# The shared feed-forward of a gated attention and mixture-of-experts block, made transposed

### What is the reference?

```python
x = x + tanh(g_xattn) * attention(layernorm(x), ctx, Wq, Wkv_expand, Wout)
xf = layernorm(x).reshape(-1, 512)
weights, idx = top_k(softmax(xf @ gate_w.T), 2)
h = einsum('td,eid->eti', xf, w1)
g = silu(h) * einsum('td,eid->eti', xf, w3)
eo = einsum('eti,edi->etd', g, w2)
y = einsum('etd,te->td', eo, one_hot(idx) weighted by weights)
z = silu(xf @ ws1.T) * (xf @ ws3.T) @ ws2.T
x = x + tanh(g_ffn) * (y + z)
```

### Which lines change?

Before, for each tile of 128 tokens, the tokens' transposed rows (`x2T`) are the loaded side and the shared weights move, 512 columns (both halves of the hidden layer) in twelve matmuls. The gated values come out with tokens on the partitions (`gg`, in SBUF), so TensorE transposes them in two pieces of 128x128 (`turn_g`), and ScalarE and VectorE split the transposed copy from PSUM into `gT`. After, 128 columns of a weight are the loaded side and 256 tokens move: a `hidden` call makes one half of the inner width for two tiles, in 2 x 12 matmuls of 256 columns. The result is transposed already. The gated product is written back into its own PSUM bank, and `gated_hi` and `gated_lo` split it into `gT`. So the bank is held until `gated_lo`, and `down` waits for both parts of a pair of tiles. The second tile's `turn_x2` moves to the end of the iteration before, ahead of the last `project_out`, as `hidden` needs two tiles from its start; the router runs in one piece of four tiles; banks, and in the last attention and last feed-forward the order of `down`, `base`, `rows_hot`, `send_lists` and `hidden`, are changed.

```diff
-            def hidden(f, i):
-                split_done(f + 1, "x2", i)
-                if i >= 2:
-                    pe.wait_ge(g_ready, 4 * f + i - 1)
-                product(mm_bank[i % 2][:, :], [(lambda h, c=c: x2T[:, h, c, i * P:(i + 1) * P],
-                                                lambda h, c=c: shared_w(h, c)) for c in range(DC)]).then_inc(h_mm, 1)
-
-            def turn_g(f, i):
-                pe.wait_ge(g_ready, 4 * f + i + 1)
-                turn_tile(f + 1, "g", i)
+            def hidden(f, k):
+
+                at, part = k // 2 * 2 * P, k % 2
+                split_done(f + 1, "x2", k // 2 * 2 + 1)
+                if k >= 2 and not (isinstance(f, int) and f == B - 1):
+                    pe.wait_ge(g_lo, 4 * f + k - 1)
+                for n in range(2):
+                    rows_of = slice(n * INTER + part * P, n * INTER + (part + 1) * P)
+                    last = product(hidden_bank(f, k)[:, n * 2 * P:(n + 1) * 2 * P],
+                                   [(lambda h, c=c: shared_w(h, c)[:, rows_of],
+                                     lambda h, c=c: x2T[:, h, c, at:at + 2 * P]) for c in range(DC)])
+                last.then_inc(h_mm, 1)
 
             def down(f, i):
-                split_done(f + 1, "g", i)
+                pe.wait_ge(g_lo, 4 * f + i // 2 * 2 + 2)
...
@@ TensorE, feed_forward
-                turn_x2(f, 1)
                 hidden(f, 0)
                 scores(c, 3)
                 turn_x2(f, 2)
+                turn_x2(f, 3)
                 hidden(f, 1)
-                turn_x2(f, 3)
-                turn_g(f, 0)
-                router(0, 2)
+                split_done(c, "x2", 3)
+                router(f, 0, 4).then_inc(lg_mm, 1)
                 hidden(f, 2)
-                split_done(c, "x2", 3)
-                router(2, 4).then_inc(lg_mm, 1)
                 turn_x(c, 0)
-                turn_g(f, 1)
-                down(f, 0)
                 hidden(f, 3)
                 turn_x(c, 1)
-                turn_g(f, 2)
+                down(f, 0)
+                turn_x(c, 2)
                 down(f, 1)
-                turn_x(c, 2)
-                turn_g(f, 3)
+                turn_x(c, 3)
                 down(f, 2)
-                turn_x(c, 3)
                 count_pairs(f)
                 down(f, 3)
@@ VectorE
-                V.scalar_tensor_tensor(out=gg[:, i, :], in0=uu[:, s, :], scalar=0.5 * S_G / (S_LN * S_W) ** 2,
-                                       in1=mm_bank[s][:, INTER:2 * INTER], op0=ALU.mult,
+                V.scalar_tensor_tensor(out=h[:, 0:INTER], in0=uu[:, s, :], scalar=0.5 * S_G / (S_LN * S_W) ** 2,
+                                       in1=h[:, INTER:2 * INTER], op0=ALU.mult,
                                        op1=ALU.mult).then_inc(g_ready, 1)
+
+            def gated_lo(b, k):
+
+                dve.wait_ge(g_hi, 4 * b + k + 1)
+                lo(g_turned(k, 1), g_of(b, k), g_turned(k, 0)).then_inc(g_lo, 1)
...
@@ VectorE, iteration
                 x1_and_statistics(b, 2)
                 turn_lo(b + 1, "x2", 0)
+                turn_lo(b + 1, "x2", 1)
                 head_max(b + 1, 2)
                 make_x1(b, 3)
@@ VectorE, last_feed_forward
                 last_place(f)
+                rows_hot()
                 hidden(f, 1)
-                base(f - 1, 1)
-                rows_hot()
                 blocks_hot()
@@ TensorE, iteration
                         turn_x2(b, 0)
+                        turn_x2(b, 1)
```

More of the change, by code:

```diff
@@ L295, in w_home @@
             return arena16[:, at:at + HALF // 2], arena16[:, at + HALF:at + HALF + HALF // 2]
[L297 to L299 removed]
+        LAST_TURNS = (*((B - 1, "p", i) for i in range(2 * PER)), *((B, "x2", i) for i in range(PER)))
         def turn_no(b, kind, i):
@@ L314, in turn_no @@
             else:
-                at = {"x2": range(PER), "g": range(PER, 3 * PER, 2), "x": range(PER + 1, 3 * PER, 2),
-                      "p": range(3 * PER, 5 * PER)}[kind][i]
-                start = 4 * PER + 5 * PER * (b - 1)
+                at = {"x2": range(PER), "x": range(PER, 2 * PER), "p": range(2 * PER, 4 * PER)}[kind][i]
+                start = 4 * PER + 4 * PER * (b - 1)
             return start + at + 1, turn_bank[at % 2]
@@ L334, in down_bank, with hidden_bank, attend_bank, logits_bank @@
                 return mm_bank[2 + i % 2]
-            return (score_bank[1], mm_bank[2], mm_bank[3], mm_bank[2])[i] if f == B - 2 else mm_bank[3 - i % 2]
+            if f == B - 2:
+                return (score_bank[1], mm_bank[2], mm_bank[3], mm_bank[0])[i]
+            return (mm_bank[2], mm_bank[1], mm_bank[3], mm_bank[2])[i]
+        def hidden_bank(f, k):
+            if isinstance(f, int) and f == B - 1 and k >= 2:
+                return turn_bank[k - 2]
+            return mm_bank[k % 2]
+        def attend_bank(b, g):
+            return score_bank[g] if isinstance(b, int) and b == B - 1 and g < 2 else mm_bank[g]
+        def logits_bank(f):
+            return score_bank[0] if isinstance(f, int) and f == B - 1 else mm_bank[3]
+        def g_turned(k, h):
+            return gT[:, k // 2 * 2:k // 2 * 2 + 2, h, k % 2, :]
+        def g_of(f, k):
+            return hidden_bank(f, k)[:, 0:INTER].rearrange("p (i t) -> p i t", i=2)
         def out_bank(b, i):
@@ L810, in split_half, with send_lists @@
                 hi(whi[:, cols], raw[:, cols], S_W).then_inc(w_hi, 1)
-            def send_lists():
+            def send_lists(g0, g1):
                 act.wait_ge(sent_step, 3)
-                for g in range(2 * PER):
+                for g in range(g0, g1):
                     act.wait_ge(row_hot, g + 1)
@@ L845, in feed_forward @@
                 turn_hi(c, "x", 0)
-                turn_hi(c, "g", 1)
                 router_exp(f)
                 norm1(f + 2, 1)
+                gated_hi(f, 2)
                 norm1(f + 2, 2)
                 tanh_h(f, 3)
[L851 to L858, removed]
+                turn_hi(c, "x", 1)
+                norm1(f + 2, 3)
+                gated_hi(f, 3)
+                turn_hi(c, "x", 2)
+                image_scale(2 * c - 1)
+                turn_hi(c, "x", 3)
                 fill_k(f + 2)
             def last_attention(b, f):
-                turn_hi(b, "x2", 1)
                 tanh_h(f, 0)
@@ L893, in last_feed_forward @@
                 turn_hi(c, "x2", 3)
-                turn_hi(f, "g", 2)
-                turn_hi(f, "g", 3)
+                gated_hi(f, 0)
                 router_exp(f)
                 tanh_h(f, 1)
+                send_lists(0, 2)
                 tanh_h(f, 2)
-                send_lists()
+                send_lists(2, 2 * PER)
+                got0_high()
+                gated_hi(f, 1)
                 tanh_h(f, 3)
-                got0_high()
-                for i in range(PER):
-                    turn_hi(c, "g", i)
+                gated_hi(f, 2)
+                gated_hi(f, 3)
             def probabilities_hi(b, i):
@@ L1741, in down @@
                         pe.wait_ge(base_ready, 4 * f + i - 1)
[L1742 to L1745, removed]
+                elif f == B - 2 and i == 3:
+                    pe.wait_ge(g_lo, 4 * (B - 1) + 1)
+                elif f == B - 1:
+                    if i == 0:
+                        pe.wait_ge(base_ready, 4 * (B - 2) + 2)
+                    if i >= 2:
+                        pe.wait_ge(base_ready, 4 * (B - 2) + 2 * i - 1)
                 product(down_bank(f, i)[:, :], [(lambda h, c=c: gT[:, i, h, c, :],
@@ L1763, in count_pairs, with place_lists @@
                 last.then_inc(pos_mm, 1)
-            def place_lists():
+            def place_lists(g0, g1):
                 pe.wait_ge(base_ready, 4 * (B - 2) + 1)
-                for g in range(2 * PER):
+                for g in range(g0, g1):
                     pe.wait_ge(hots, 2 * g + 2)
@@ L1772, in place_lists @@
                                             in_block[:, g, :], send[:, :, g, :], start=g == 0, stop=g == 2 * PER - 1)
-                last.then_inc(lists_mm, 1)
+                if g1 == 2 * PER:
+                    last.then_inc(lists_mm, 1)
             def find_entries():
@@ L1822, in project_out @@
             def project_out(b, i, order):
+                if isinstance(b, int) and b == B - 1 and i >= 2:
+                    pe.wait_ge(g_lo, 4 * (B - 2) + i + 1)
                 for n, g in enumerate(order):
```

130 lines of the change are left out of this document (62 added, 68 removed).

### Where does the old version spend its time?

The page is one execution under the profiler, slowest core; times in us unless marked ns, Lnnn a source line. Parts: engine busy times, 40 slices in busy tenths (PEclk is TensorE's granted clock), DMA queues, the critical chain, the costliest instruction groups (busy, mean ns, idle before and its releaser), DMA issues.

```text
span 445.1 us, 8477 instructions
## 1 busy us (share of the span) xinstructions
PE 411.5 (92%) x2837; PEld 230.1 (52%) x2838; DVE 306.5 (69%) x664; ACT 239.6 (54%) x432; POOL 229.3 (52%) x207
## 2 busy tenths in 40 slices
PE   7989888999999999998988899999999999999980
PEld 7565445555545555455553455555555555555540
DVE  5988998889588895899879899744444444444430
ACT  3797785676646766856334358644343434344330
POOL 5019435637356772589443326565645556555422
PEclk9999999999999999999999999999999999999996
DMA  8940001607006066075344789575665756565543
GB/s 296 420 183 2 1 8 64 237 2 235 5 1 237 1 211 242 1 273 164 129 145 131 219 308 244 94 134 111 121 124 106 125 112 115 107 124 122 80 66 47
DMA packets 20769, 59.52 MB, mean 134 GB/s; under 512 B 3521, under 2 KB 3521, under 8 KB 20354
## 3 DMA queue, kind: packets, MB, share of 16 engines
q0 software_dynamic: 9504, 20.55, 25.4%
q1 hardware_dynamic: 11234, 38.56, 24.7%
HBM read 35.93 MB, written 23.17 MB: 133 GB/s over the span
## 4 chain that ended last, share of the span: by engine, by line
PE 64%; DVE 16%; ACT 6%; POOL 6%; issue 4%; DMA 1%; POOLq 0%; DVEq 0%; ACTq 0%
PE bank L1675 49%; PE bank L1680 10%; DVE arena L1067 4%; PE bank L1817 2%; POOL GT L620 2%; ACT arena L710 2%; POOL arena L595 2%; DVE mv L1103 2%; ACT arena L758 1%; DVE xn L1157 1%; PE bank L1828 1%; PE bank L1805 1%; ACT rows L818 1%; DVE x_sb L1286 1%; POOL ln L561 1%
## 5 line engine op out<-in xcount | busy, mean ns | idle before, releaser
L1675 PE MATMUL bank<-arena,GT 128*128 x468 | 107.4, 379 | 0.0
L694 POOL DMA_INDIRECT out<-rows,entry x39 | 62.1, 1592 | 66.6 <-issue 33.1
L1675 PE MATMUL bank<-arena,gT 128*128 (+1 forms) x336 | 80.2, 375 | 2.5 <-DVE x_sb L1286 1.3
L1675 PEld LDWEIGHTS bank<-arena,GT 128*128 128x128 f16 x468 | 45.8, 98 | 46.5
L710 ACT ACTIVATE arena<-bank 128x512 f16<-128x512 f32 (+1 forms) x88 | 48.3, 587 | 21.6 <-PE bank L1675 11.4
L671 POOL DMA_INDIRECT rows<-xrows,entry x39 | 38.9, 997 | 31.5 <-PE bank L1680 11.0
L1675 PEld LDWEIGHTS bank<-arena,gT 128*128 128x128 f16 x336 | 32.5, 98 | 38.7 <-issue 3.2
L1067 DVE SCALAR_TENSOR_TENSOR arena<-bank,arena 128x512 f16<-128x512 f32 (+1 forms) x72 | 44.5, 664 | 10.8 <-ACT arena L710 10.6
L1066 DVE TENSOR_TENSOR gT<-bank,gT 128x256 f16<-128x256 f32 x55 | 23.2, 421 | 40.0 <-ACT gT L710 40.0
L1041 ACT ACTIVATE rows<-bank,weight 128x512 f32<-128x512 f32 x38 | 26.1, 687 | 38.0 <-PE bank L1675 38.0
L1631 DVE SCALAR_TENSOR_TENSOR uu<-th,bank 128x256 f32<-128x256 f32 x39 | 16.4, 421 | 43.3 <-ACT th L1008 42.8
(11 more groups left out here) (177 smaller groups left out, 670.3 us busy)
## 6 DMA issues: line engine op xcount, KB each, us to landing
x_sb<-in_experts SPq DMA_DIRECT2D x9, 768.0 KB, 5.0
rows<-in_experts SPq DMA_DIRECT2D x6, 768.0 KB, 6.2
xrows<-xn SPq DMA_DIRECT2D x16, 256.0 KB, 5.2
out<-x_sb SPq DMA_DIRECT2D x16, 256.0 KB, 4.9
image<-GT SPq DMA_DIRECT2D x5, 768.0 KB, 4.2
arena<-image SPq DMA_DIRECT2D x10, 384.0 KB, 4.0
x_sb<-in_x SPq DMA_DIRECT2D x1, 2048.0 KB, 16.9
x_sb<-in_x SPq DMA_DIRECT2D x2, 512.0 KB, 4.1
```

Source lines behind the costliest of these rows:

```text
L694: nc.gpsimd.indirect_dma_start(out=out, out_offset=bass.IndirectOffsetOnAxis(ap=entry[:, 1, j:j + 1], axis=0), in_=Y[:, j % RING, :], in_o ...
L1675: last = nc.tensor.matmul(dst, a, b, start=n == 0, stop=n == len(steps) - 1)
```

### How long did it take before?

| what | value |
|---|---|
| median of three timed runs | 449.94 us |
| the profiled execution's own time | 446.82 us |
| its span in the profile | 445.1 us |
| TensorE matmul busy (PE) | 411.5 us, 92% |
| VectorE busy (DVE) | 306.5 us, 69% |
| ScalarE busy (ACT) | 239.6 us, 54% |
| GpSimd busy (POOL) | 229.3 us, 52% |
| mean granted TensorE clock | 0.992 |

### What happened to the run time?

The edit hardly moved the run time (-0.29%).

The changed kernel takes 448.39 us (median of 21 runs, 446.61 to 454.56), the kernel before 449.91 us (21 runs beside them, 448.28 to 451.69). The ratio of the two is 0.9971, with an interval of 0.9958 to 0.9983: 1.3 us faster, between 0.8 and 1.9. The forecast was 3.5 us. The profiled execution of the changed kernel is one of two slow ones, with a time of its own of 454.54 us, 6 us over the median, and its last attention is longer than in the other profiles.

The account below looks back on a forecast made before the run. TensorE was taken to bound the shared feed-forward stages, VectorE being busier in the last. Savings of 1.0 us in each of two iterations and 0.5 to 1.5 us in the last feed-forward made about 3.5 of 449.94: 446.5 us, range 440.5 to 451.5.

Parts of the forecast that it names:

- Each full iteration saves 1.0 us: Iterations 1 and 2, with the shared feed-forward: 1.0 us saved in each, from less TensorE work and a wait gone.
- 0.8 us of transposes: TensorE in each full iteration: transposes of gated values removed, 0.4 us for two tiles, 0.8 us an iteration.
- a wait of 0.48 us gone: TensorE in an iteration: the 0.48 us wait ahead of the last but one transpose of gated values goes.
- 0.5 us of a longer wait back: Iterations: third tile's normalised rows come about 0.5 us later, so TensorE waits about 0.9 us for them, not 0.34.
- The last attention gives nothing either way: Last attention: one or two transposes go, but banks are held until VectorE, running behind, has split them; no net change.
- The last feed-forward saves 0.5 to 1.5 us: Last feed-forward: one-hot rows and ScalarE's scaling start about 1.5 us earlier, VectorE gives back half or more; 0.5 to 1.5 us saved.
- the expert part stays: Expert part behind the last feed-forward: claimed to stay as it was.
- the reason forecast: Last feed-forward: one-hot rows, and ScalarE's 4.78 us of scaling behind them, start about 1.5 us earlier.
- The strongest way to the other side: Third and fourth hidden products: longer-held banks make TensorE wait 1 to 2 us each, lists 2 us later; about 455 us.

### Why was the prediction right and wrong?

The forecast was 446.5 us, 3.5 us faster. Measured were 448.39 us against 449.91, a ratio of 0.9971 (0.9958 to 0.9983), so about 1.3 us faster. The main cause: the change saves 2.2 us in the two full iterations; the hand-ordered last attention, put at nothing, gives 1.35 us of it back in new waits; and the last feed-forward, put at 0.5 to 1.5 us saved, saves nothing that can be seen, as a hidden product in it ran at half clock in each of seven profiles, 1.4 to 1.7 us longer.

1. *Each full iteration saves 1.0 us.* Right in size, and in part by luck. The two iterations take 109.1 to 109.2 us in each of eight profiles with the iterations as changed, against 111.3 and 111.4 before: 1.1 us each. The terms given for it, 0.8 us of transposes and a wait of 0.48 us gone, 0.5 us of a longer wait back, add up to 0.8 us and not to 1.0. TensorE bounds the iterations and lost 1.27 us of busy time in each (53.28 to 52.00), more than the 0.8 us. The wait of 0.48 us, ahead of the last pair of gated transposes, went. The wait for the third tile's normalised rows, forecast to grow from 0.34 to 0.9 us, grew to 0.7. A new wait of 1.1 to 1.2 us for VectorE's last low half, ahead of the third down product, wasn't foreseen; others went, so the idle time stayed between 2.2 and 2.8 us. With 1.55 us of TensorE time put back in short dummy transposes, an iteration grew by 0.40 and 0.60 us alone, as the rest fell into idle time, and stayed 0.6 to 0.7 us under the kernel before. So about half of the gain is order and not the transposes.

2. *The last attention gives nothing either way.* This step failed. In three profiles at full clock it took 38.1 us instead of 36.8: 1.35 us lost. TensorE's idle time grew by 1.54 us there, in two waits. The router for four tiles needs the fourth tile's low half, which VectorE made behind a sum over heads of 1.21 us, and TensorE stood 1.19 us there, where it hadn't waited at all before. The wait for the third tile's normalised rows grew from 0.34 to 0.70 us, which the forecast counted in the iterations and left out here. The forecast priced the held banks and not the data that a pair needs. With the low half made ahead of the sum, the router's wait fell to nothing, but waits of 0.42 and 0.18 us for held banks came up behind it: the stage took 37.7 us, 0.9 us over the kernel before, and the kernel 446.73 us, against 447.21 for the change as it stands beside it, a difference within the intervals. So the order of the low half is worth 0.45 us, and the rest is the later rows and the banks. With the change in the two full iterations alone, the stage took 36.75 and 36.76 us, as before. The clock can double this loss: of five profiles with the wait of 1.2 us, the product behind it took 4.36 and 4.18 us in two (granted clock 0.62 over the first of them, so mostly 1.2 GHz and for the rest 2.4 GHz) and 2.78 us in three. Those two stages came to 41.7 and 44.8 us, and not through this product alone: ScalarE also stood 0.95 and 2.33 us for something that the profile doesn't name, and in the longer one the clock fell again (mean 0.92 of the stage).

   The Trainium skill, "TensorE: Matmul & The Clock Gate", part 1, says that TensorE has a low and a high clock and that the gate follows how busy the engine has been. Two of these five profiles agree with a fall behind a new wait and three do not, so the wait alone doesn't decide it.

3. *The last feed-forward saves 0.5 to 1.5 us, and the expert part stays.* This failed too. Together the two take 224.4 to 225.8 us in seven profiles of the changed last stage, and 225.2 us in the second profile of the kernel before (223.6 us in the first). VectorE's chain from the positions to the lists is shorter, 9.2 to 9.4 us instead of 10.1, but not for the reason forecast: with the one-hot rows put back behind the hidden part it took 9.40 us, so their earlier start is worth at most 0.2 us; what is left of the edit there is a base moved out of the chain. This was then lost ahead of the chain, where the hidden product behind the router ran at half clock (4.2 to 4.45 us instead of 2.78) in each profile of the changed stage, and behind it, in the expert part, which grew by 0.4 to 1.8 us. The new last feed-forward did save something against an old one with the same trouble: with the change in the full iterations alone the old one also had a product at half clock (4.44 us), besides a stall of 3.9 us on ScalarE, and the two parts took 226.7 and 226.8 us, 0.9 to 2.4 us more than with the new one. In the expert part the stores of the base rows go out later, and a gather of GpSimd waits 9.2 to 11.2 us for them. With the bases ahead of the hidden part it waited 6.2 us and the expert part took 190.5 us, but the last feed-forward took 35.4 us and the kernel 449.0 us: the loss moved, and was not won back.

4. *The clock, for which the forecast has no term.* The mean granted clock was 0.985 over the 21 timed runs of the changed kernel and 0.988 over 12 more, against 0.990 over the 24 runs of the kernel before beside the latter. In these 24 runs, 11 at 0.991 to 0.994 took 448.0 to 448.4 us and 13 at 0.987 to 0.990 took 449.6 to 450.1 us. Of the 12 runs of the changed kernel beside them, four at 0.992 to 0.994 took 445.3 to 446.6 us, four at 0.987 and 0.988 took 447.0 to 447.6 us, and four at 0.982 to 0.984 took 448.7 to 451.2 us. So at a like clock the change is 2.0 to 2.6 us faster, and over all of these runs, by their means, 1.4 us. An estimate from these figures is that 0.6 to 1.2 us of the gain went with the lower clock. The runs show that the change and the lower clock go together, and not what makes it fall.

5. *The profile that the prices were read from.* The profiled execution before took 446.82 us, 3.1 us less than the median and less than any of the 81 timed runs beside the experiments (447.99 at least), and its last feed-forward was 1.7 us shorter than in a second profile, which has a stall of 3.9 us on ScalarE in it. A stage whose end depends on such a stall can't be priced to 1 us from one execution.

6. *The strongest way to the other side: held banks cost 1 to 2 us at each third and fourth hidden product.* It was real and small. With the router's wait out of the way, the waits for held banks were 0.42 and 0.18 us in the last attention.

The ledger, against the second profile of the kernel before: 2.2 us saved in the iterations, 1.35 us lost in the last attention, and in the last feed-forward and the experts together anything from 0.8 us saved to 0.7 us lost. That is 0.15 to 1.65 us faster, where 1.3 (0.8 to 1.9) was measured. The forecast's own terms, 2.0 us, nothing and 0.5 to 1.5 us, make 2.5 to 3.5 us, so its 3.5 us is the upper end of its own sum. Left open is why the clock halves in the last feed-forward in every profile with changed iterations and in neither profile of the kernel before; about half of that kernel's runs lose 1.6 us at a lower clock as well, and none of these was profiled. With the change in the full iterations alone, code and wait of 2.5 us ahead of the product were those of the kernel before, and still it took 4.44 us instead of 2.75, twice. Open too is what ScalarE waits for in its stalls.

### What carries over to other kernels?

When a product is changed to take tiles in pairs, look at each place where the second tile of the pair is made: a step that could start on one tile now starts when the last is split, and what another engine does ahead of that split (here 1.2 us of a sum) becomes a wait of the engine that bounds the stage. Time removed from the bounding engine came through in the repeated iterations (1.1 us each for 1.27 us), while hand-ordered stages at the end, fitted to old arrival times, need their own reckoning. Take two profiles of the kernel before, don't price a stage from an execution that lies 3 us under the median, and compare the granted clock over all runs, as a change of 0.003 to 0.004 in its mean went with 1.6 us here.

### What did the hardware show that was not expected?

- The granted clock fell behind a short wait in a kernel that is 91% busy. The same twelve 512-column matmuls behind the same 2.5 us wait took 2.75 us in the kernel before and 4.44 us, in both of two profiles, with the change in earlier iterations alone. In one execution of the changed kernel, the stretches around the fall in the last attention (window and length, busy us of PE, PEld, DVE, ACT and POOL, the granted clock, the DMA engines' busy share, GB/s):

```profile
194.00:198.00 4.00, 2.85 (x56) 2.40 (x57) 3.90 (x9) 1.81 (x3) 3.51 (x3) 0.78 1.01 356
198.00:202.00 4.00, 4.00 (x32) 3.35 (x30) 2.76 (x6) 1.17 (x3) 3.75 (x3) 0.79 0.11 43
```

  The mean is 0.78 and 0.79 there, so the clock was at its lower level for less than half of these 8 us, after TensorE had stood 1.19 us.

- The same happens at the first product with the attention weights, in front of every changed iteration and behind the same wait. It ran at half the clock in the kernel with two iterations changed (first line) and at the full clock in the kernel before (second line). Of the seven profiles of kernels with the whole change it was slow in two (4.44 and 4.16 us) and took 2.77 us in others.

```profile
57.08 4.41 PE L1860 MATMUL bank<-arena 64*32 64x512 f16 x48 [1.73 <-DVE arena L1083]
```

```profile
57.00 2.77 PE L1817 MATMUL bank<-arena 64*32 64x512 f16 x48 [1.73 <-DVE arena L1067]
```

  The profiles in which it was slow reach iteration 1 at 74.7 to 75.2 us and the others at 73.2 to 73.4.

- ScalarE stood 3.9 us ahead of one instruction, for something that the profile calls remote, in the second profile of the kernel before and in both of the one with two iterations changed, and not in the first profile of the kernel before. From 229 to 233 us, where it ended, the 16 DMA engines were busy 0.89 to 0.93 of the time in these three profiles, but 0.98 in the one without the stall, so busy DMA engines alone don't bring it about. The cause isn't shown. The Trainium skill, "Runtime: NRT & Kernel Launch", instruction fetch mechanics, says that each engine's instructions are fetched in blocks by a DMA queue of its own; a block that comes late would look like this, but no run here shows that it was one.
